# First masks kept, first rows spread by TensorE, later columns turned before they are stored

## The chip, the cores and the metric

The kernel runs on one NeuronCore of one Trainium2 chip. The metric is the device time of one execution in microseconds (us). The engines named here are PE (TensorE, matrix products; PEld is its weight load), DVE (VectorE), ACT (ScalarE), POOL (GpSimd) and SP (SyncE, which here only issues transfers).

## What is computed

`x` is (2708, 256), `adj` is (2708, 2708) with about 0.6% of its entries nonzero. The reference, cut to what matters here:

```python
h   = layernorm(x)
A   = adj with its diagonal set to zero
node_support = A @ h                                   # support stage
for each of 3 heads:                                   # attention stage
    e_plus, e_minus = leaky_relu(of (A > 0) @ hW and (A < 0) @ hW)
    att = where(A > 0, e_plus[None, :], NEG_INF); att = where(A < 0, e_minus[None, :], att)
    edge_support += (softmax(att, axis=1) * A) @ (h @ W[head])
x = x + diag * gru(node_support, h) + diag * gru(edge_support / 3, h)   # GRU stage
x = x + mixture_of_experts(layernorm(x))                                # FFN stage
```

## The kernel before

The 2708 rows are padded to 22 tiles of 128 (`NT = 22`, `NP = 2816`). The stages run one after another: norm, support, attention, GRU, FFN.

**Support stage.** For each tile `t` of 128 rows of the adjacency, a tile (128 x 2816) is loaded into one of two slots of `a_ring`, DVE clears the diagonal and writes the positive mask `pos` in bfloat16 (L494), ACT and DVE split the tile into a high and a low part, and PE forms the products. Two slots `pos[:, u]` are used in turn, so each mask is overwritten two tiles later. The engines' code has the first three tiles written out and the rest in a loop. When it ends, SP has loaded tile 0 again (L412), and DVE has made its mask again in `mask` (L532).

**Attention stage.** The output's rows are cut into 6 chunks of 452 columns (`CW`, `NCK`) of the transposed problem. A row of the attention needs a logit's shift and a scale for each head, 6 numbers per row. They come from *row sums*: for each tile of 128 rows, the mask of the tile (DVE L983) is multiplied with a table (PE L1094, 22 matmuls, `row_sums`), and DVE picks shift and scale from the result into `cols[:, t]` (`pick`, L988 to L997). There they stand as columns, one row of the problem on each partition. The products need them as rows, the same in all partitions. So each tile's columns are stored to `row_scratch` in DRAM by a transfer of 4-byte elements (SP L835, `store_cols`, each waiting for the one before), and for each chunk one transfer reads 6 rows of 452 back, broadcast to all partitions, into `rows[c % 2]` (SP L844, `load_rows`). Chunk `c` needs the tiles up to `TG * (c + 1) - 1`, with `TG = 4`.

The work of a chunk is 22 *units* `j`. For each unit ACT makes three sigmoids from `rows` (L935, `exps`), DVE multiplies them with the adjacency block `adj` (L1007, `weights`), ACT casts the result to a high part (L942, `high`), DVE forms the low part (L1023, `low`), and PE runs 18 matmuls of 452 columns (`products`: L1108 and L1112 on the high part, L1118 on the low part). Unit 21 is short: 6 matmuls. After a chunk's last unit, DVE scales the 6 sums out of `psA` in two steps (`scaled`, L1013), and PE projects them with the heads' weights into `psX` (`project`, L1133 to L1138). All of this is one list of *items* `s`, units and scaled steps, with the two scaled steps of chunk `c` placed after the first two units of chunk `c + 1` (`LATE = 2`).

The order on each engine is written out by hand from that list. In item `s`: ACT does `high(s)` and then `exps(s + 3)`; DVE does the first step (weights or scaled) of item `s + 2` and then `low(s)`; PE does the products of `s`, with `project` before unit 2. `w_hi` and `w_lo` have three slots, so `high(s)` waits until PE has finished item `s - 3`. The queues are in order: what stands behind a waiting instruction waits too. The sums of the next chunk's tiles are placed by `sums_at`: at units 6, 9, 12 and 15 on PE; their mask one item earlier and their `pick` one item later on DVE; the load of tile `t + 2` one item later on SP (L829) and the clearing of its diagonal on POOL (L895); `store_cols` two items later, and `load_rows` behind the chunk's last store.

Ahead of chunk 0 the sums of tiles 0 to 3 run alone: DVE makes masks 1 to 3, PE sums, DVE picks, SP stores four times, then loads the rows.

## Time and profile before

| | us |
|---|---|
| median of three executions | 1378.5 |
| lowest, highest | 1377.21, 1382.23 |
| the profiled execution | 1377.42 |
| its span in the trace | 1375.8 |
| PE busy in the span | 1173.3 (85%) |
| DVE busy | 925.5 (67%) |
| ACT busy | 732.1 (53%) |
| POOL busy | 116.9 (8%) |
| mean granted clock of PE | 0.927 of full speed |

A line of the timeline gives the start, the time it covers, engine, source line, operation, the tile written and the tiles read, how many instructions it merges, and in brackets the idle time ahead of it and what ended that. A merged line covers all its instructions. Times in all views count from the start of the span. The span and the time of the same execution differ by 1.6 us, which lie around the span.

### The profile page before, as it was taken

How to read it: one execution, taken by the hardware profiler on the slowest of the kernel's cores; microseconds unless marked ns; L12 is line 12 of the kernel's file. 1: busy time of each engine (PE TensorE's matmuls, PEld its weight loads, DVE VectorE, ACT ScalarE, POOL GpSimd, SP SyncE). 2: the span in 40 equal slices, each digit the busy share in tenths (PEclk: the TensorE clock that was granted, in tenths of full speed). 3: DMA queues.
4: the chain of work that ended last, by engine and by line, in shares of the span. 5: the costliest groups of instructions: out<-in, count | busy, mean ns of one | idle time of the engine just before them, and what ended most of it. 6: DMA issues, size and time to landing. Idle time of an engine off the chain costs nothing. (4 is left out here: it accounts for less than half of the span.)

```text
span 1375.8 us, 17246 instructions
## 1 busy us (share of the span) xinstructions
PE 1173.3 (85%) x6285; PEld 1016.1 (74%) x6285; DVE 925.5 (67%) x1180; ACT 732.1 (53%) x940; POOL 116.9 (8%) x108
## 2 busy tenths in 40 slices
PE   5799999414996997997989799999399999759995
PEld 5788888314885986986878689898278888548884
DVE  5566666515786786795967678886256665755766
ACT  2466666206655764864754577685243332236664
POOL 1100000200010000100000001010000000030323
PEclk9999999756998998999999899999699999869998
DMA  6255555513552373374156224420231110010001
GB/s 235 88 184 183 183 183 183 227 41 88 132 126 88 97 159 102 104 133 129 48 132 126 87 57 107 131 81 7 81 130 46 46 46 23 9 69 1 21 25 38
DMA packets 65924, 136.78 MB, mean 99 GB/s; under 512 B 22370, under 2 KB 52834, under 8 KB 60226
## 3 DMA queue, kind: packets, MB, share of 16 engines
q1 hardware_dynamic: 55714, 90.77, 24.4%
q10 hardware_dynamic: 7536, 36.91, 7.5%
q0 software_dynamic: 2608, 8.26, 1.7%
q8 instruction: 37, 0.61, 0.2%
q14 instruction: 29, 0.24, 0.1%
HBM read 124.31 MB, written 11.60 MB: 99 GB/s over the span
## 5 line engine op out<-in xcount | busy, mean ns | idle before, releaser
L935 ACT ACTIVATE logit<-a_rows,ecol 128x452 f32<-128x452 f32 x396 | 236.7, 662 | 112.7 <-DMA a_rows<-row_scratch 112.7
L1108 PE MATMUL a_psA<-a_w_hi,h_mov 128*128 128x452 f32 x792 | 217.5, 386 | 91.8 <-ACT a_w_hi L942 75.6
L942 ACT CAST a_w_hi<-logit 128x1356 fp32r<-128x1356 f32 x144 | 190.6, 1326 | 170.3 <-PE a_psA L1118 134.0
L1007 DVE TENSOR_TENSOR logit<-logit,a_adj 128x1356 f32<-128x1356 f32 x132 | 208.2, 1577 | 93.2 <-ACT logit L935 80.3
L1108 PEld LDWEIGHTS a_psA<-a_w_hi,h_mov 128*128 128x128 f32 x792 | 153.6, 198 | 112.3 <-issue 57.6
L1023 DVE TENSOR_TENSOR a_w_lo<-logit,a_w_hi 128x1356 fp32r<-128x1356 f32 x138 | 218.2, 1581 | 18.3 <-ACT a_w_hi L942 18.3
L1112 PE MATMUL a_psA<-a_w_hi,h_mov 128*128 128x452 f32 x756 | 202.4, 377 | 0.0
L1118 PE MATMUL a_psA<-a_w_lo,h_mov 128*128 128x452 f32 x756 | 180.6, 376 | 3.9 <-DVE a_w_lo L1023 3.9
L558 PE MATMUL s_psS<-h_mov,s_hi 128*128 128x512 f32 x462 | 170.6, 408 | 3.4 <-DVE s_hi L499 3.4
L1118 PEld LDWEIGHTS a_psA<-a_w_lo,h_mov 128*128 128x128 f32 x756 | 146.7, 194 | 17.5 <-DVE a_w_lo L1023 4.3
L1112 PEld LDWEIGHTS a_psA<-a_w_hi,h_mov 128*128 128x128 f32 x756 | 148.4, 196 | 13.9
L559 PE MATMUL s_psS<-h_mov,s_lo 128*128 128x256 f32 x462 | 131.0, 284 | 0.0
L558 PEld LDWEIGHTS s_psS<-h_mov,s_hi 128*128 128x128 f32 x462 | 88.1, 191 | 23.0 <-issue 3.5
L559 PEld LDWEIGHTS s_psS<-h_mov,s_lo 128*128 128x128 f32 x462 | 88.1, 191 | 0.0
L496 DVE TENSOR_TENSOR s_lo<-a_ring,s_hi 128x2688 fp32r<-128x2688 f32 x22 | 65.1, 2959 | 21.0 <-ACT s_hi L435 21.0
L435 ACT CAST s_hi<-a_ring 128x2816 fp32r<-128x2816 f32 x22 | 56.1, 2550 | 22.6 <-DVE a_ring L490 22.6
L2454 PE MATMUL f_psO<-f_w,f_hid_hi 128*128 128x512 f32 x176 | 64.4, 399 | 4.0 <-DVE f_hid_lo L2316 2.9
L2316 DVE TENSOR_TENSOR f_hid_lo<-f_hid,f_hid_hi 128x512 fp32r<-128x512 f32 (+1 forms) x48 | 37.2, 779 | 38.2 <-ACT f_hid_hi L2234 38.2
L1846 ACT ACTIVATE r_n<-r_t,r_b 128x512 f32<-128x512 f32 (+1 forms) x24 | 16.5, 688 | 85.0 <-DVE r_t L1920 85.0
L1983 PE MATMUL r_psR<-r_hi,r_w_hi 128*128 (+2 forms) x96 | 37.4, 390 | 22.7 <-DVE r_lo L1907 22.5
L439 ACT ACTIVATE s_negpart<-a_ring 128x2816 bf16<-128x2816 f32 x22 | 56.0, 2544 | 0.0
L895 POOL TENSOR_TENSOR a_ring<-a_ring,notid 128x128 f32<-128x128 f32 x21 | 19.0, 906 | 394.3 <-DMA a_ring<-in_adj_t 394.3
(253 smaller groups left out, 1868.7 us busy)
## 6 DMA issues: line engine op xcount, KB each, us to landing
a_ring<-in_adj_t SPq DMA_DIRECT2D x24, 1408.0 KB, 8.4
a_adj<-in_adj_f SPq DMA_DIRECT2D x132, 226.0 KB, 2.6
a_ring<-in_adj_t ACTq DMA_DIRECT2D x20, 1408.0 KB, 5.9
a_rows<-row_scratch SPq DMA_DIRECT2D x6, 1356.0 KB, 6.9
a_ring<-in_gru_w SPq DMA_DIRECT2D x4, 768.0 KB, 5.0
normedT_scratch<-n_hT POOLq DMA_DIRECT2D x11, 256.0 KB, 2.4
r_x<-in_x_tiles SPq DMA_DIRECT2D x1, 2816.0 KB, 10.6
supportT_scratch<-s_sT POOLq DMA_DIRECT2D x21, 128.0 KB, 2.2
```

The source lines that it names most:

```text
L435: act.copy(hi[:, u], a_ring[:, u]).then_inc(hi_done, 1)
L496: dve.tensor_tensor(lo[:, u, 0:TAIL], a_ring[:, u, 0:TAIL], hi[:, u, 0:TAIL].bitcast(F32), ALU.subtract)
L558: pe.matmul(psS[:, u, :], hi[:, u, b], h_mov[:, j, :], start=(j == 0), stop=False)
L559: pe.matmul(psS[:, u, 0:D], lo[:, u, b], h_mov[:, j, 0:D], start=False, stop=False)
L935: last = act.activation(w[:, s % WS, hd], rows[c % 2][:, hd], ACT.Sigmoid, bias=ecol[:, j, hd:hd + 1])
L942: act.copy(w_hi[:, s % SS], w[:, s % WS]).then_inc(hi_done, 1)
L1007: dve.tensor_tensor(w[:, s % WS], w[:, s % WS], a, ALU.mult).then_inc(w_done, 1)
L1023: dve.tensor_tensor(w_lo[:, s % SS], w[:, s % WS], w_hi[:, s % SS].bitcast(F32), ALU.subtract).then_inc(lo_done, 1)
L1108: last = pe.matmul(psA[:, HEADS * d + hd, 0:CW], h_mov[:, j, high], w_hi[:, q, hd], start=(j == 0), stop=tail)
L1112: pe.matmul(psA[:, HEADS * d + hd, 0:CW], h_mov[:, j, low], w_hi[:, q, hd], start=False, stop=False)
L1118: last = pe.matmul(psA[:, HEADS * d + hd, 0:CW], h_mov[:, j, d * P:(d + 1) * P], w_lo[:, q, hd], start=False, stop=False)
L2454: pe.matmul(psO[:, q, :], hid_hi[:, e, cols], w2[:, e, :], start=(e == 0), stop=False)
```

## The change

1. The support stage writes the masks of tiles 0 to 3 into four places of `logit`, which is free then, and they stay there. The first five tiles are written out in the code, and the loop starts at tile 5. The attention stage's first four sums read these masks; DVE makes no mask for them.
2. At the end of the support stage SP loads tiles 4 and 5, and tile 0 isn't loaded and masked again. At the start of the attention stage tiles 1 to 5 are no longer loaded.
3. The rows of chunk 0 don't pass through DRAM. For tile `t` PE multiplies each column of `cols[:, t]`, broadcast over 128 columns, with the identity: 6 matmuls in float32, 24 in all (`spread_row`). ACT copies the results from `psA` to `rows[0]`.
4. For the later chunks, the columns of a whole chunk (4 tiles; 5 for chunk 1; 2 for chunk 5) are transposed by one PE instruction (`turn_cols`), copied by ACT to `colsT`, and stored as rows of 128 elements, one transfer for each tile with no wait between them. Then the rows are loaded as before. The place of the turn is three items after the last sums (`turned_at`): unit 18 of chunk 0, unit 15 of chunks 1 to 3, unit 9 of chunk 4.
5. The first of the next-but-one chunk's tiles is summed at unit 21 (chunks 0 to 3), between the last unit and the next chunk. In chunks 1 to 4 the sums at 6, 9 and 12 are then for the remaining tiles.
6. The two scaled steps stand one behind the other on DVE, ahead of the low part of the next chunk's unit 0.
7. Loads of tiles on SP and their clearing on POOL come one item earlier. The tables `v` and `v_rest` are in `rows`, and the raw weights `gw_raw` at the end of `logit`. POOL clears the attention stage's semaphores in the GRU stage.

The core of the diff:

```diff
@@ support_stage
+        def mask_of(t, u):
+            return sh["first_masks"][t] if isinstance(t, int) and t < TG else pos[:, u]
-            sp.dma_start(a_ring[:, 0], adj_t[0]).then_inc(adj_here, 16)
+            for u in range(2):
+                ...
+                sp.dma_start(a_ring[:, u], adj_t[TG + u]).then_inc(adj_here[u], 16)
-            dve.tensor_scalar(sh["mask"][:], a_ring[:, 0], 0.0, None, ALU.is_gt).then_inc(sh["mask_done"], 1)
@@ attention_stage
-    def sums_at(s, shift=0):
+    def turned_tiles(c):
+        return range(TG * c - (c == 1), tiles_of(c)[-1] + 1)
+    def sums_at(s):
         c, j = unit_of.get(s, (NCK, 0))
+        if j == NT - 1 and c + 2 < NCK:
+            return TG * (c + 2)
+        k = (j - 6) // 3 + (c > 0)
+        if c + 1 < NCK and j >= 6 and j % 3 == 0 and k < len(tiles_of(c + 1)):
+            return TG * (c + 1) + k
+    turned_at = {sums_item[tiles_of(c)[-1]] + 3: c for c in range(1, NCK)}
@@ sync
-            def store_cols(t):
-                sp.wait_ge(cols_done, t + 1)
-                if t:
-                    sp.wait_ge(cols_out, 16 * t)
-                sp.dma_start(row_dram[:, t * P:(t + 1) * P].rearrange("h p o -> p h o"), ...
+            def store_cols(c):
+                sp.wait_ge(colsT_done, c)
+                for k, t in enumerate(turned_tiles(c)):
+                    sp.dma_start(row_dram[:, t * P:(t + 1) * P],
+                                 colsT[2 * HEADS * k:2 * HEADS * (k + 1), :]).then_inc(cols_out, 16)
@@ scalar
+            for t in tiles_of(0):
+                act.wait_ge(spread_done, t + 1)
+                i = slice(t * P, min((t + 1) * P, CW))
+                act.copy(rows[0][:, :, i], spread_in(t)[:, :, 0:i.stop - i.start]).then_inc(row0_set, 1)
...
                 if s + AHEAD_E in unit_of:
                     exps(s + AHEAD_E)
+                if s in turned_at:
+                    act.wait_ge(cols_turned, c)
+                    act.copy(colsT[0:n, :], psX[0:n, 0, 256:256 + P]).then_inc(colsT_done, 1)
@@ vector
-                if s + AHEAD_W < ITEMS - KD:
+                if s + AHEAD_W < ITEMS - KD and scaled_of.get(s + AHEAD_W, (0, 0))[1] == 0:
                     first_step(s + AHEAD_W)
+                    if s + AHEAD_W in scaled_of:
+                        first_step(s + AHEAD_W + 1)
@@ tensor
+                for k in range(2 * HEADS):
+                    last = pe.matmul(spread_in(t)[:, k, 0:n], cols[:, t, k:k + 1].to_broadcast([P, P]), ident[:, 0:n], ...
+            def turn_cols(c):
+                pe.wait_ge(cols_done, ts[-1] + 1)
+                pe.transpose(psX[0:n, 0, 256:256 + P], cols[:, ts[0]:ts[-1] + 1]..., ident[:]).then_inc(cols_turned, 1)
-            for t in tiles_of(0):
-                row_sums(t)
+            for t in range(TG + 2):
+                if t < TG:
+                    row_sums(t)
+                if t >= 2:
+                    spread_row(t - 2)
```

Where instructions move. First PE at the start of the attention stage, before the change; `a_vt` is the table of the sums, `psX` their result:

```order
L1143 MATMUL a_psX<-ident,a_low_high 6x128
L1145 MATMUL a_psX<-a_spread_diag,ones 128x6
L1094 MATMUL a_psX<-a_vt,mask 128x252 x22
L1094 MATMUL a_psX<-a_vt,a_mask 128x252 x22
L1094 MATMUL a_psX<-a_vt,mask 128x252 x22
L1094 MATMUL a_psX<-a_vt,a_mask 128x252 x22
L1108 MATMUL a_psA<-a_w_hi,h_mov 128x452 x3
```

The same place after it:

```order
L1180 MATMUL a_psX<-ident,a_low_high 6x128
L1182 MATMUL a_psX<-a_spread_diag,ones 128x6
L1110 MATMUL a_psX<-a_vt,logit 128x252 x66
L1121 MATMUL a_psA<-ident,a_cols 128x128 x6
L1110 MATMUL a_psX<-a_vt,logit 128x252 x22
L1121 MATMUL a_psA<-ident,a_cols 128x128 x12
L1121 MATMUL a_psA<-ident,a_cols 128x68 x6
L1144 MATMUL a_psA<-a_w_hi,h_mov 128x452 x3
```

The masks are read from `logit`, and 24 spreading matmuls stand behind the sums, in front of the first product.

Next ACT around the turn of chunk 0, at items 18 and 19; L935 is L941 now, and L942 is L948. Before:

```order
L942 CAST a_w_hi<-logit 128x1356
L935 ACTIVATE logit<-a_rows,ecol 128x452 x3
L942 CAST a_w_hi<-logit 128x1356
L935 ACTIVATE logit<-a_rows,ecol 128x452 x3
L942 CAST a_w_hi<-logit 128x1356
```

After:

```order
L948 CAST a_w_hi<-logit 128x1356
L941 ACTIVATE logit<-a_rows,ecol 128x452 x3
L985 COPY a_colsT<-a_psX 30x128
L948 CAST a_w_hi<-logit 128x1356
L941 ACTIVATE logit<-a_rows,ecol 128x452 x3
```

The copy out of PSUM, which waits for PE's transpose behind item 18, stands ahead of the cast of item 19.

Last DVE at the change from chunk 0 to chunk 1; `a_psA` is what the scaled steps read. Before:

```order
L1007 TENSOR_TENSOR logit<-logit,a_adj 128x1356
L1020 TENSOR_TENSOR a_w_hi<-logit,a_w_hi 32x1356
L1013 TENSOR_TENSOR logit<-a_psA,a_rows 128x1356
L1023 TENSOR_TENSOR a_w_lo<-logit,a_w_hi 128x1356
L1013 TENSOR_TENSOR logit<-a_psA,a_rows 128x1356
L1023 TENSOR_TENSOR a_w_lo<-logit,a_w_hi 128x1356
```

After:

```order
L1000 TENSOR_SCALAR mask<-a_ring 128x2816
L1024 TENSOR_TENSOR logit<-logit,a_adj 128x1356
L1037 TENSOR_TENSOR a_w_hi<-logit,a_w_hi 32x1356
L1030 TENSOR_TENSOR logit<-a_psA,a_rows 128x1356 x2
L1040 TENSOR_TENSOR a_w_lo<-logit,a_w_hi 128x1356
L1005 TENSOR_REDUCE a_zs<-a_psX 128x84
```

Both scaled steps come ahead of the low part, a mask ahead of the last unit, and a `pick` behind.

## Rows read from the trace of the kernel before

**Rows 1.** Waits, 321 to 985 us: who waited for whom, total, times, longest.

```profile
ACT logit L935 <- DMA a_rows<-row_scratch: 112.7, 5, 57.4
...
PE a_psA L1108 <- ACT a_w_hi L942: 75.6, 5, 46.5
...
DVE logit L1007 <- POOL a_adj L902: 5.4, 1, 5.4
```

**Rows 2.** Timeline of PE, start of the attention stage.

```profile
262.89 4.87 PE L1094 MATMUL a_psX<-a_vt,mask 128*128 128x252 bf16 x22 [9.14 <-DVE a_vt L1057]
...
278.76 2.66 PE L1094 MATMUL a_psX<-a_vt,a_mask 128*128 128x252 bf16 x22
327.97 1.47 PE L1108 MATMUL a_psA<-a_w_hi,h_mov 128*128 128x452 f32 x3 [46.55 <-ACT a_w_hi L942]
```

**Rows 3.** Timeline of SP's transfer queue, same stretch.

```profile
274.55 31.92 SPq L835 DMA_DIRECT2D row_scratch<-a_cols  x4
314.30 0.36 SPq L844 DMA_DIRECT2D a_rows<-row_scratch  x1
```

**Rows 4.** Timeline of ACT: two copies out of PSUM, and exps that waited for rows.

```profile
248.28 0.37 ACT L460 COPY s_sT<-s_psT 128x256 f32<-128x256 f32 x1 [0.99 <-PE s_psT L569]
...
321.45 5.17 ACT L935 ACTIVATE logit<-a_rows,ecol 128x452 f32<-128x452 f32 x9 [57.39 <-DMA a_rows<-row_scratch]
...
419.17 1.79 ACT L935 ACTIVATE logit<-a_rows,ecol 128x452 f32<-128x452 f32 x3 [14.15 <-DMA a_rows<-row_scratch]
...
895.19 0.89 ACT L948 COPY a_esT<-a_psX 128x904 f32<-128x904 f32 x1
```

**Rows 5.** Timeline of DVE: first and last operation of one pick.

```profile
274.44 0.39 DVE L988 TENSOR_REDUCE a_zs<-a_psX 128x84 f32<-128x252 f32 x1
...
275.93 0.18 DVE L997 RECIPROCAL a_cols<-a_zm 128x3 f32<-128x3 f32 x1
```

**Rows 6.** Timeline of PE: four float32 matmuls as eight instructions; one transpose.

```profile
30.24 1.71 PE L333 MATMUL n_psU<-n_wa,n_hT 128*128 128x6 f32 x8
...
252.08 0.38 PE L1143 MATMUL a_psX<-ident,a_low_high 128*6 128x128 f32 x1 [2.93 <-DVE a_low_high L1029]
```

**Rows 7.** Timeline of PE, chunk 0 to 1: items 18, 19, 20, 21, first projection.

```profile
407.12 0.77 PE L1108 MATMUL a_psA<-a_w_hi,h_mov 128*128 128x452 f32 x3
...
410.78 0.78 PE L1108 MATMUL a_psA<-a_w_hi,h_mov 128*128 128x452 f32 x3
...
422.23 1.50 PE L1108 MATMUL a_psA<-a_w_hi,h_mov 128*128 128x452 f32 x3 [7.60 <-ACT a_w_hi L942]
...
428.66 1.39 PE L1108 MATMUL a_psA<-a_w_hi,h_mov 128*128 128x452 f32 x6
...
442.53 0.37 PE L1133 MATMUL a_psX<-a_w_hi,a_gw 128*128 128x452 f32 x1
```

**Rows 8.** DMA issues: size of one, median us from issue to landing.

```profile
a_rows<-row_scratch SPq DMA_DIRECT2D x6, 1356.0 KB, 6.9
...
supportT_scratch<-s_sT POOLq DMA_DIRECT2D x21, 128.0 KB, 2.2
...
row_scratch<-a_cols SPq DMA_DIRECT2D x22, 3.0 KB, 9.1
```

**Rows 9.** Timeline of PE, chunk 1 to 2: item 20, first projection.

```profile
533.91 1.50 PE L1108 MATMUL a_psA<-a_w_hi,h_mov 128*128 128x452 f32 x3 [6.82 <-ACT a_w_hi L942]
...
554.10 0.37 PE L1133 MATMUL a_psX<-a_w_hi,a_gw 128*128 128x452 f32 x1
```

**Rows 10.** Timeline of PE, chunk 4 to 5, whose rows came in time.

```profile
871.80 0.85 PE L1108 MATMUL a_psA<-a_w_hi,h_mov 128*128 128x452 f32 x3 [1.82 <-DVE logit L1013]
...
874.67 0.88 PE L1108 MATMUL a_psA<-a_w_hi,h_mov 128*128 128x452 f32 x3 [1.41 <-DVE logit L1013]
```

**Rows 11.** Windows: busy us and instructions of each engine; PEclk, DMA share, GB/s.

```profile
871.00:875.00 4.00, 1.79 (x8) 1.36 (x9) 4.00 (x4) 3.79 (x6) 0.00 (x0) 1.00 0.79 303
```

**Rows 12.** Timeline of PE in chunk 3, behind the sums at unit 9.

```profile
719.17 2.63 PE L1118 MATMUL a_psA<-a_w_lo,h_mov 128*128 128x452 f32 x6 [3.90 <-DVE a_w_lo L1023]
```

More of the change, by code:

```diff
@@ L94, in build @@
         adj_t_here = keep.enter_context(nc.semaphore("adj_t_here"))
-        adj_here = keep.enter_context(nc.semaphore("adj_here"))
+        adj_here = [keep.enter_context(nc.semaphore(f"adj_here{u}")) for u in range(2)]
         chunk0_here = keep.enter_context(nc.semaphore("chunk0_here"))
@@ L112, in build @@
             )
+            flat = shared["logit"][:].rearrange("p h n -> p (h n)")
+            half = NP // 2
+            shared["first_masks"] = [flat[:, half * t:half * (t + 1)].bitcast(BF16) for t in range(TG)]
             with ExitStack() as sums:
@@ L520, in _ @@
             prepare(1, 1)
-            for t in (1, 2):
+            for t in (1, 2, 3, 4):
                 turn(t, t % 2)
-            with dve.Fori(1, NT // 2 - 1) as i:
+            with dve.Fori(2, NT // 2 - 1) as i:
                 turn(2 * i + 1, 1)
@@ L922, in _ @@
                         fix_adj(NT * c + j)
-                t = sums_at(s, 1)
-                if t is not None and t + 2 < NT and t >= TG:
-                    fix_tile(t + 2)
+                if s in sums_item.values() and sums_at(s) + 2 < NT:
+                    fix_tile(sums_at(s) + 2)
         @block.scalar
@@ L1078, in _ @@
                 low(s)
-                t = sums_at(s, -1)
-                if t is not None:
-                    make_mask(t)
-                t = sums_at(s, 1)
-                if t is not None:
-                    pick(t)
+                if s in sums_before:
+                    make_mask(sums_before[s])
+                if s in sums_after:
+                    pick(sums_after[s])
         @block.tensor
@@ L1088, in row_sums @@
             def row_sums(t):
-                pe.wait_ge(mask_done, t + 1)
+                if t >= TG:
+                    pe.wait_ge(mask_done, t - TG + 1)
+                m = sh["first_masks"][t] if t < TG else mask[t % 2][:]
                 if t >= 2:
@@ L1093, in row_sums, with spread_row @@
                     r = slice(0, P if j < NT - 1 else CROWS)
-                    last = pe.matmul(psX[:, t % 2, 0:3 * NV], mask[t % 2][r, j * P:(j + 1) * P],
+                    last = pe.matmul(psX[:, t % 2, 0:3 * NV], m[r, j * P:(j + 1) * P],
                                      vt[r, j].rearrange("p q c -> p (q c)"), start=(j == 0), stop=(j == NT - 1))
                 last.then_inc(z_done, 1)
+            def spread_row(t):
+                pe.wait_ge(cols_done, t + 1)
+                n = min(P, CW - t * P)
+                if t >= HEADS:
+                    pe.wait_ge(row0_set, t - HEADS + 1)
+                for k in range(2 * HEADS):
+                    last = pe.matmul(spread_in(t)[:, k, 0:n], cols[:, t, k:k + 1].to_broadcast([P, P]), ident[:, 0:n],
+                                     start=True, stop=True)
+                last.then_inc(spread_done, 1)
+            def turn_cols(c):
+                ts = turned_tiles(c)
+                pe.wait_ge(cols_done, ts[-1] + 1)
+                if c > 1:
+                    pe.wait_ge(colsT_done, c - 1)
+                n = len(ts) * 2 * HEADS
+                pe.transpose(psX[0:n, 0, 256:256 + P], cols[:, ts[0]:ts[-1] + 1].rearrange("p t c -> p (t c)"),
+                             ident[:]).then_inc(cols_turned, 1)
             def products(c, j):
@@ L1155, in _ @@
                     products(c, j)
-                    t = sums_at(unit_no(c, j))
-                    if t is not None:
-                        if t in (tiles_of(c + 1)[0], tiles_of(c + 1)[0] + 1) and c:
+                    s = unit_no(c, j)
+                    if s in turned_at:
+                        turn_cols(turned_at[s])
+                    if s in sums_item.values():
+                        turns = [turned_at[i] for i in turned_at if i <= s]
+                        if turns:
+                            pe.wait_ge(colsT_done, max(turns))
+                        if c and j < NT - 1:
                             pe.wait_ge(esT_done, c)
-                        row_sums(t)
+                        row_sums(sums_at(s))
             for d in range(KD):
@@ L2025, in _ @@
             natural(LAST, GSIZE[LAST])
+        @block.gpsimd
+        def _(pool):
+            pool.sem_clear(range(released[0], released[1] + 1))
 def ffn_stage(nc, ident, eps, a_ring, x1, stats, wr_in, br_in, w1_in, b1_in, w2_in, b2_in,
```

120 lines of the change are left out of this document (55 added, 65 removed).

## The prediction

> **What bounds the kernel now.** I read the page first: PE is busy 85% of the span, so time can only be won where PE stands still or runs at half clock, and it has its widest hole where the attention stage starts. The waits of that stage [rows 1] name one cause: ACT's exps wait 112.7 us in five waits for `a_rows`, the transfer that brings the broadcast rows, and PE waits 75.6 us in five waits for ACT's casts. One of the five is the start (46.5 us of PE, 57.4 of ACT), the other four are the changes from chunk 0 to 1, 1 to 2, 2 to 3 and 3 to 4. The change from 4 to 5 is not among them: only two tiles are summed there and the rows are in time. So the kernel is bound by PE inside a chunk, and by the way of six numbers per row through DRAM at the start and at four changes.
>
> At the start the sums are done when PE's fourth group ends at 281.4 [rows 2]. Then four stores are issued one after another over 32 us, the load goes out at 314.30 [rows 3], ACT begins at 321.45 [rows 4], and PE's first product at 327.97.
>
> At a change [rows 7]: PE runs out of items at the end of item 19, at 414.63 (422.23 less 7.60), because ACT stands in the exps of the next chunk's unit 0, with the casts of items 20 and 21 behind them. The rows come at 419.17 [rows 4], PE goes on 3.06 later.
>
> **1. The start.** PE's first sums begin at 262.89 whatever the change does: they wait for the table. They took 4.87 us at half clock, later groups 2.66 [rows 2]. Now nothing separates them: 262.9 + 4.9 + 3 x 2.6 = 275.6. A pick takes 1.7 us (274.44 to 276.11) [rows 5] and two `psX` slots are there, so the picks of tiles 0 to 2 hide beside PE's sums, and the last is done before its spread is due. The spreads are 24 matmuls in float32. The nearest row is a float32 product with 128 x 128 weights: four matmuls are eight instructions in 1.71 us, 0.2 each [rows 6]. So one tile is 12 x 0.2 = 2.4 and four are 9.7: PE ends at 285.3. ACT's copies are of 768 elements a partition, between 0.37 for 256 and 0.89 for 904 [rows 4]; all but the last (408 elements, 0.5) hide beside the next spread. ACT starts its exps at about 285.8 instead of 321.45: **-35.7 us**. From there to the first product the same work follows, 6.5 us, and PE starts at half clock again as it does now (1.47 for three matmuls against 0.77 to 0.78 later [rows 2, 7]). The bounds: 0.2 a matmul (one pass) gives 4.9 us less; 0.38 an instruction, the single transpose of rows 6, gives 8.5 more. I take 0.2 an instruction, since shape and type agree.
>
> The DVE masks taken out (three at the start, one in the support stage), the tile loads and POOL's clearing were beside other work or in this same hole. POOL's low part of the projection weights, which ACT also waits for, was done before the first store went out, so it isn't last now either.
>
> **2. What a turn costs.** `high(s)` now runs as soon as PE ends item `s - 3`, so ACT is nearly three items ahead. At a turn, ACT's copy waits for a transpose behind PE's products of the same item. Behind it on ACT stand the cast of the next item and the exps after it; DVE's low part and PE wait for that cast. So PE is drained: transpose 0.38 [rows 6], copy at most 0.37 [rows 4], cast 1.3 (3.06 less exps 1.79): **2.0 us** each. Then ACT needs 1.3 + 1.8 = 3.1 us for an item and PE 3.7 (407.12 to 410.78 [rows 7]), so the lead returns and no second gap follows. No row shows the bounds better: at least 1.3 for the cast alone, at most the 3.9 of a late low part [rows 12].
>
> **3. When the rows come.** Let T be PE's end of the item with the turn. Copy done at T + 0.7; 4 issues of 0.38 (0.36 for the one alone [rows 3]) = 1.5, or 5 for chunk 1 = 1.9; landing L; then the load, 6.9 [rows 8]. For L the rows of the trace lie far apart: 9.1 us for today's store of 3 KB in 4-byte elements, 2.2 for a store of 128 KB in runs of 512 bytes [rows 8]. The new stores are runs of 512 bytes, so I take 2.2: rows at T + 11.4 (T + 11.8 for chunk 1). The Trainium skill, "DMA: Bandwidth & Descriptors", section "Rules for kernel authors", says that a last dimension that isn't contiguous becomes one descriptor per element; by that rule the new stores lose what makes today's slow, and the sum stays as it stands. The row of 9.1 taken as it is would make it 29 us more, the first rival below.
>
> **4. Change 0 to 1.** The turn is at item 18, T = 410.78. Before, T to the first projection took 442.53 - 410.78 = 31.75. After: rows at T + 11.8, PE starts item 20 3.06 later at T + 14.9. Item 20 ran at half clock, 6.43 (422.23 to 428.66) [rows 7]; the same again: 21.3. Short unit 21, 1.4: 22.7. The new sums, 2.6: 25.3; meanwhile DVE does both scaled steps (the first lets PE go on 1.82 after unit 21 [rows 10], the second follows at once), so the gaps of 1.82 and 1.41 that rows 10 shows are filled. Two units, 7.4: 32.7. **+1.0 us**: the extra tile is inside it, and the wait for rows isn't shorter here.
>
> **5. Changes 1 to 2, 2 to 3, 3 to 4.** The last sums are now at unit 12 and the turn at 15. PE has four items between turn and item 20: it wants item 20 at T + 2.0 + 4 x 3.7 = 16.8, so the rows are wanted at T + 13.7 and come at 11.4: 2.3 us of slack, no idle. Before, from the end of item 19 to the first projection: 554.10 - (533.91 - 6.82) = 27.0 [rows 9], and 28.1 and 27.8 at the other two. After: 3.7 + 1.4 + 2.6 + 7.4 = 15.1, plus 0.5 because DVE has a mask more and delivers unit 21 late, plus the turn 2.0, less the sums no longer at unit 15, 2.6: 15.0. Three times: 82.9 - 45.0 = **-37.9 us**.
>
> **6. Change 4 to 5.** Turn +2.0, the gap of 1.41 gone (scaled steps together), one tile of sums fewer (-2.6): **-2.0 us**.
>
> **7. Queues passed.** On SP the blocks of store and load stand between loads of `adj`, four slots deep, as today. On POOL a tile's clearing waits for its load with the diagonal blocks behind it. That cost 5.4 us of DVE once, in chunk 3 [rows 1], and 3.9 of PE plus half a clock for a unit [rows 12]. One item earlier, the block that is behind it is that of unit `s + 3`: in chunk 3 again (unit 12), and now in chunk 2 (unit 9), where DVE has the wait for the sums to hide it. **+0.5**, between 0 and 6.5.
>
> **The sum** against the profiled execution: 1377.4 - 35.7 + 1.0 - 37.9 - 2.0 + 0.5 = 1303.3. That execution is 1.1 us below the median of the three, so I say **1304.0** against 1378.5.
>
> **Rivals.**
> - *The stores stay slow.* If a store lands after 9.1 us, whatever its runs (the label for it is today's size, 3 KB), the rows are 6.9 later: change 0 to 1 +6.9; the next three lose the slack and pay 4.6 of idle and 2.7 for a unit at half clock (6.43 - 3.7), +22. 1333. For it: it is the row of the same tile. Against: the shape differs.
> - *The turns cost clock.* If the gap of 2.0 us drops PE to the lower level for a unit, five times 2.7: 1318. For it: after 7.60 idle and then short gaps a unit ran at half clock [rows 7]. Against: at the change 4 to 5 gaps of 1.82 and 1.41 within 4 us left the granted clock at 1.00 [rows 10, 11]. The Trainium skill, "TensorE: Matmul & The Clock Gate", section "A second HAM failure mode: psum-queue depth-cycling", says that frequent short idle spells between groups of matmuls make the clock swing; by it the time would be this rival's, 1318, and the window of rows 11 speaks against it for a single spell.
> - *Stores land one behind another* (this one is slower than before). Five stores in series at 9.1 each: rows of chunk 1 at T + 53.1, 41.3 later; the next three at T + 44.1, 30.4 idle and 2.7 clock each; chunk 5 still has ten units of cover. +141: 1445. It decides from about 5.2 us per store in series (17 stores less 14 us against the 75 won). For it: today's four at the start take 32 us in a row [rows 3]; against: the code makes each wait for the one before, the new code doesn't.
> - *The start is won only in part*, because spreads cost as much an instruction as the single transpose (+8.5): 1312. Or the passes are cheaper and the wait at change 0 to 1 shorter: down to 1295.
> - *It does less than it says*: something else holds the rows of chunk 0, such as the loads of the first blocks. With the whole hole left it would be 1340. These loads stood behind tile loads that are gone, so I give it little.
>
> **How the numbers follow.** Forecast with its small terms (1295 to 1313) 0.62; clock 0.12; slow stores 0.11; lower than 1295 0.08; less than it says 0.04; series 0.03. The range 1290 to 1323 holds the first two and part of the others. A difference of 0.5% (7 us) is about what can be told from no change. All cases but the last lie more than that below: faster 0.96, same 0.01, slower 0.03.
>
> **What would show it.** Start: ACT's first exps near 286, four groups of sums without idle between, spreads of 2.4 us. Turns: PE idle of 2.0 ahead of items 19 or 16, ended by ACT's cast, with clock 1.00. Rows: stores landing in about 2.2; exps waiting for `a_rows` once, in chunk 0, PE idle about 9 there; at the next three, no wait of PE on ACT and no gap on the scaled steps. It would be wrong if the load of the rows took over 9 us beside the loads of `adj`, or if ACT, waiting at the turn, left PE more than one gap.

## The result, and the profile after

| | before | after |
|---|---|---|
| median | 1378.97 us (4 runs, 1377.21 to 1382.23) | 1289.63 us (4 runs, 1288.01 to 1292.55) |
| ratio, 95% interval | 1 | 0.935 (0.933 to 0.938) |
| profiled execution, its span | 1377.42, 1375.8 | 1288.01, 1286.3 |
| mean granted clock of PE | 0.927 | 0.960 |

The change takes 89 us off where 75 were forecast: 1289.6 for 1304.0, 0.4 below the lower end of the range. Between marks that both traces have, the span divides like this. Marks are PE's first tile of sums, its first product, the first projection of each chunk, the first matmul of the GRU stage, and the end; the working of the last column is the prediction's.

| from, to | before | after | difference | forecast |
|---|---|---|---|---|
| start, first sums | 262.89 | 261.93 | -0.96 | 0 |
| first sums, first product | 65.08 | 25.00 | -40.08 | -35.7 |
| first product, projection of chunk 0 | 114.56 | 115.02 | +0.46 | +1.0 |
| chunk 0, chunk 1 | 111.57 | 98.62 | -12.95 | -12.6 |
| chunk 1, chunk 2 | 112.62 | 99.81 | -12.81 | -12.6 |
| chunk 2, chunk 3 | 119.18 | 102.89 | -16.29 | -12.6 and +0.5 |
| chunk 3, chunk 4 | 95.02 | 93.07 | -1.95 | -2.0 |
| chunk 4, chunk 5 | 81.79 | 81.79 | 0 | 0 |
| projection of chunk 5, GRU | 31.70 | 27.25 | -4.45 | 0 |
| GRU, end | 381.34 | 380.94 | -0.40 | 0 |

**The start.** PE's timeline of the changed kernel, the stretch of [rows 2]:

```profile
261.93 9.66 PE L1110 MATMUL a_psX<-a_vt,logit 128*128 128x252 bf16 x66 [8.88 <-DVE a_vt L1074]
271.52 1.60 PE L1121 MATMUL a_psA<-ident,a_cols 128*128 128x128 f32 x12
272.96 2.65 PE L1110 MATMUL a_psX<-a_vt,logit 128*128 128x252 bf16 x22
275.54 4.24 PE L1121 MATMUL a_psA<-ident,a_cols 128*128 128x128 f32 x36
286.93 1.47 PE L1144 MATMUL a_psA<-a_w_hi,h_mov 128*128 128x452 f32 x3 [7.15 <-ACT a_w_hi L948]
```

Three tiles of sums, a spread, the fourth tile and three spreads follow each other without a gap. The 36 instructions of the last three spreads take 4.24: 0.12 each, not 0.2 (the last twelve have 68 columns; the twelve of the first spread took 1.60, 0.13 each). The hole of 46.55 ahead of the first product is 7.15 now. ACT, same place, against [rows 4]:

```profile
279.81 0.50 ACT L971 COPY a_rows<-a_psA 128x408 f32<-128x408 f32 x1 [0.49 <-PE a_psA L1121]
280.40 2.92 ACT L941 ACTIVATE logit<-a_rows,ecol 128x452 f32<-128x452 f32 x5
```

**The change from chunk 0 to 1.** PE, against [rows 7]:

```profile
370.44 0.27 PE L1131 MATMUL a_psX<-ident,a_cols 128*30 128x128 f32 x1
372.27 0.89 PE L1144 MATMUL a_psA<-a_w_hi,h_mov 128*128 128x452 f32 x3 [1.57 <-ACT a_w_hi L948]
...
384.07 1.50 PE L1144 MATMUL a_psA<-a_w_hi,h_mov 128*128 128x452 f32 x3 [7.84 <-ACT a_w_hi L948]
...
390.55 1.50 PE L1144 MATMUL a_psA<-a_w_hi,h_mov 128*128 128x452 f32 x6 [0.47 <-DVE a_w_hi L1037]
391.89 2.66 PE L1110 MATMUL a_psX<-a_vt,mask 128*128 128x252 bf16 x22
...
401.95 0.37 PE L1170 MATMUL a_psX<-a_w_hi,a_gw 128*128 128x452 f32 x1
```

The turn costs 372.27 - 370.44 = 1.83, of it 1.57 idle. Item 20 still waits 7.84 and starts at half clock. SP's queue and ACT tell how the rows come:

```profile
371.02 2.04 SPq L855 DMA_DIRECT2D row_scratch<-a_colsT  x5
374.62 0.40 SPq L863 DMA_DIRECT2D a_rows<-row_scratch  x1
```

```profile
370.75 0.26 ACT L985 COPY a_colsT<-a_psX 30x128 f32<-30x128 f32 x1 [10.76 <-PE a_psX L1131]
370.91 1.31 ACT L948 CAST a_w_hi<-logit 128x1356 fp32r<-128x1356 f32 x1
381.01 1.23 ACT L941 ACTIVATE logit<-a_rows,ecol 128x452 f32<-128x452 f32 x2 [8.79 <-DMA a_rows<-row_scratch]
```

Five stores are issued in 2.04 and have all landed 1.56 later, when the load goes out. One behind the other at the 2.2 assumed they would have taken 11; so either they run side by side or each takes far less. The exps start at T + 10.6 (T is 370.44 here).

**The change from chunk 1 to 2** (PE, against [rows 9]). Between the turn's gap and the projection nothing waits any more:

```profile
470.77 0.89 PE L1144 MATMUL a_psA<-a_w_hi,h_mov 128*128 128x452 f32 x3 [1.57 <-ACT a_w_hi L948]
...
489.29 1.38 PE L1144 MATMUL a_psA<-a_w_hi,h_mov 128*128 128x452 f32 x6
490.51 2.66 PE L1110 MATMUL a_psX<-a_vt,mask 128*128 128x252 bf16 x22
493.10 0.88 PE L1144 MATMUL a_psA<-a_w_hi,h_mov 128*128 128x452 f32 x3
...
500.57 0.37 PE L1170 MATMUL a_psX<-a_w_hi,a_gw 128*128 128x452 f32 x1
```

The waits, 321 to 985 us, against [rows 1], and the transfers (KB of one, median us to landing), against [rows 8]:

```profile
ACT a_colsT L985 <- PE a_psX L1131: 53.8, 5, 10.8
...
PE a_psA L1144 <- ACT a_w_hi L948: 15.7, 6, 7.8
...
DVE logit L1024 <- POOL a_adj L910: 13.0, 3, 6.4
...
ACT logit L941 <- DMA a_rows<-row_scratch: 8.8, 1, 8.8
```

```profile
a_adj<-in_adj_f SPq DMA_DIRECT2D x132, 226.0 KB, 2.5
a_ring<-in_adj_t SPq DMA_DIRECT2D x20, 1408.0 KB, 6.1
...
a_rows<-row_scratch SPq DMA_DIRECT2D x5, 1356.0 KB, 6.3
```

The 112.7 us that ACT waited for rows in five places are 8.8 in one, the change 0 to 1. PE's six waits for ACT there are that one and five turns of 1.57. New is ACT's 53.8 at the turns: it is ahead of PE and stands there for the transpose. DVE's wait for POOL went from 5.4 in one to 13.0 in three. `a_ring` is the tile load; its row of before, which counts four loads more, is:

```profile
a_ring<-in_adj_t SPq DMA_DIRECT2D x24, 1408.0 KB, 8.4
```

### The profile page after: what moved, and what is told of

Same layout as the page of the kernel before. It is cut to its first block and busy times, and to the rows that moved or that the text cites. A ratio compares the mean times of both kernels' runs of the same rounds, so it can differ in the third digit from the quotient of the medians.

```text
span 1286.3 us, 17325 instructions
## 1 busy us (share of the span) xinstructions
PE 1159.7 (90%) x6338; PEld 1005.3 (78%) x6338; DVE 911.3 (71%) x1175; ACT 734.2 (57%) x949; POOL 110.7 (9%) x105
## 5 line engine op out<-in xcount | busy, mean ns | idle before, releaser
L948 ACT CAST a_w_hi<-logit 128x1356 fp32r<-128x1356 f32 x144 | 190.6, 1324 | 120.1 <-PE a_psA L1154 82.1
L941 ACT ACTIVATE logit<-a_rows,ecol 128x452 f32<-128x452 f32 x396 | 236.7, 661 | 8.9 <-DMA a_rows<-row_scratch 8.8
L1144 PE MATMUL a_psA<-a_w_hi,h_mov 128*128 128x452 f32 x792 | 209.5, 374 | 25.1 <-ACT a_w_hi L948 22.8
L1148 PE MATMUL a_psA<-a_w_hi,h_mov 128*128 128x452 f32 x756 | 197.8, 370 | 0.0
L1144 PEld LDWEIGHTS a_psA<-a_w_hi,h_mov 128*128 128x128 f32 x792 | 148.7, 191 | 43.2 <-ACT a_w_hi L948 18.0
L1154 PE MATMUL a_psA<-a_w_lo,h_mov 128*128 128x452 f32 x756 | 176.9, 370 | 2.9 <-DVE a_w_lo L1040 2.8
L1154 PEld LDWEIGHTS a_psA<-a_w_lo,h_mov 128*128 128x128 f32 x756 | 143.0, 190 | 16.9 <-DVE a_w_lo L1040 4.7
L1148 PEld LDWEIGHTS a_psA<-a_w_hi,h_mov 128*128 128x128 f32 x756 | 144.1, 191 | 13.1
L2279 ACT ACTIVATE f_hid<-f_psT,f_b 128x512 f32<-128x512 f32 (+1 forms) x48 | 31.3, 652 | 32.6 <-PE f_psT L2493 32.5
## 6 DMA issues: line engine op xcount, KB each, us to landing
r_x<-in_x_tiles SPq DMA_DIRECT2D x1, 2816.0 KB, 11.8
```

Source lines behind the costliest of these rows:

```text
L941: last = act.activation(w[:, s % WS, hd], rows[c % 2][:, hd], ACT.Sigmoid, bias=ecol[:, j, hd:hd + 1])
L948: act.copy(w_hi[:, s % SS], w[:, s % WS]).then_inc(hi_done, 1)
L1144: last = pe.matmul(psA[:, HEADS * d + hd, 0:CW], h_mov[:, j, high], w_hi[:, q, hd], start=(j == 0), stop=tail)
L1148: pe.matmul(psA[:, HEADS * d + hd, 0:CW], h_mov[:, j, low], w_hi[:, q, hd], start=False, stop=False)
L1154: last = pe.matmul(psA[:, HEADS * d + hd, 0:CW], h_mov[:, j, d * P:(d + 1) * P], w_lo[:, q, hd], start=False, stop=False)
```

## The experiments

The runs were made in three groups, the first and third on one chip, the second on another, each with its own runs of the kernel before. That kernel took 1389.5, 1382.6 and 1391.0 in them (1379.0 beside the changed kernel's first runs). The changed kernel was run again in the second group alone, where it took 1291.1; on the chip of the first and third it was not run unaltered. So I compare variants with the changed kernel (1289.6 and 1291.1, here 1290) by time and by the marks above, not by the ratio.

**Control: the changed kernel again.**

> The changed kernel itself once more, as the control of this group of runs, since the kernel before took some 10 us more beside the last group than beside the changed kernel's first runs. Expected: its ratio to the kernel before again near 0.935.

1291.06 us against 1382.64, ratio 0.9345 (0.9327 to 0.9362). Between the marks it differs from the first trace by 1.1 at most. These 1.1 lie between the projections of chunks 3 and 4 (94.17 for 93.07). PE, behind the short unit at the change 4 to 5, idles 1.82 in both; here the half clock followed it, there it did not. First this run, then the changed kernel's first trace:

```profile
786.00:792.00 6.00, 4.18 (x14) 3.70 (x14) 5.86 (x4) 4.84 (x8) 0.00 (x0) 0.72 0.29 111
```

```profile
786.00:792.00 6.00, 4.17 (x19) 2.98 (x18) 5.28 (x4) 5.42 (x8) 0.00 (x0) 1.00 0.35 138
```

**Chunk 0 without the spread.**

```diff
-                if t >= 2:
-                    spread_row(t - 2)
...
+            turn_cols(0)
             pe.wait_ge(gw_lo, 1)
...
+            store_cols(0)
+            load_rows(0)
```

> The changed kernel, but chunk 0's rows are not spread by TensorE: its four tiles of sums are turned by one transpose, copied, stored as rows in four transfers and loaded again, as the other chunks' rows are. The first masks stay kept. My theory (the start was won by three things: no wait for masks, stores of rows in place of stores of single elements, and the spread): without the spreads the last pick ends near 275.9, the rows arrive 10.6 us behind it (what the change of chunk 0 to 1 showed), so the first exps start near 287 instead of 280.4 and the kernel takes 6 to 7 us more than the changed one, about 1296. Rival (the spread is what won the start, so that a path through memory costs what it cost before): exps near 321 again, about 1330.

1291.7 us. PE and SP's queue:

```profile
276.93 0.28 PE L1129 MATMUL a_psX<-ident,a_cols 128*24 128x128 f32 x1 [1.80 <-DVE a_cols L1012]
292.41 1.09 PE L1142 MATMUL a_psA<-a_w_hi,h_mov 128*128 128x452 f32 x2 [15.19 <-ACT a_w_hi L948]
```

```profile
277.58 1.33 SPq L855 DMA_DIRECT2D row_scratch<-a_colsT  x4
279.85 0.40 SPq L863 DMA_DIRECT2D a_rows<-row_scratch  x1
```

The forecast of 6 to 7 was too much. From first sums (262.68) to first product it is 29.73 instead of 25.00: the spread is worth 4.7 here, of a start that was shortened by 40.1. From there to the projection of chunk 0 it is 1.7 less: the turn of chunk 1 then has four tiles and not five, and PE waits 6.54, not 7.84. The rival falls.

**Chunk 0 without the spread, stored as columns.**

```diff
-            store_cols(0)
+            for t in tiles_of(0):
+                sp.wait_ge(cols_done, t + 1)
+                sp.dma_start(row_dram[:, t * P:(t + 1) * P].rearrange("h (p o) -> p h o", o=1),
+                             cols[:, t].rearrange("p (h o) -> p h o", o=1),
+                             allow_slow_non_contiguous=True).then_inc(cols_out, 16)
```

> As the run without spreads, but the rows of chunk 0 go out as four stores of single elements (from the columns, each when its pick is done, none waiting for another), and come back by the same load; the turn and its copy stay, unused. Theory (the run with stores of single elements: five of them took 27 us from first issue to the load, 5.4 each, one behind the other): four of them from 268.7 on end near 291, the first product starts some 43 us behind the first sums where it is 25.0 in the changed kernel: +18, about 1308. Rival (each costs what it cost before, near 10 us in a chain): first product 62 us behind the first sums, +37, about 1327. If they run side by side: +9, about 1298.

1303.24 us, +12 to the control, where +18 was expected.

```profile
268.78 7.82 SPq L878 DMA_DIRECT2D row_scratch<-a_cols  x4
290.68 0.36 SPq L863 DMA_DIRECT2D a_rows<-row_scratch  x1
```

Issued as each pick ends, four stores need 21.9 us up to the load: one behind the other, 5.5 each. First sums to first product is 40.98 (expected: 43). With that the 40.1 us of the start come apart: 4.7 for the spread, 11.3 for rows in place of unchained element stores (40.98 - 29.73), and 24.1 for what is left of the kernel before (65.08 - 40.98), which these runs don't divide further: its chain of waits from store to store, and its waits for masks.

**Chunks 1 to 5 stored as columns.**

```diff
-                    sp.dma_start(row_dram[:, t * P:(t + 1) * P],
-                                 colsT[2 * HEADS * k:2 * HEADS * (k + 1), :]).then_inc(cols_out, 16)
+                    sp.dma_start(row_dram[:, t * P:(t + 1) * P].rearrange("h (p o) -> p h o", o=1),
+                                 cols[:, t].rearrange("p (h o) -> p h o", o=1),
+                                 allow_slow_non_contiguous=True).then_inc(cols_out, 16)
```

> The changed kernel with one thing undone: for chunks 1 to 5 the columns are stored as single elements, 4 bytes each, from the columns themselves, five (or fewer) transfers issued behind each other at the place where the rows' stores stand; transpose, copy and all waits stay. My prediction's rival price (9.1 us to landing, side by side): rows 8 us later at each change; the first change loses 8, the three next ones have some 3 us to spare and lose near 5 each, together +22, about 1312. If the transfers of a queue run one behind the other (5 times 9.1): +36 and three times +33, about 1425. If the form of the store does not matter for landing (2 us for both): no difference, 1290. Also: if the small packets of such stores were what made tile loads slow (8.4 us median before, 6.1 after), the tile loads go back above 7 here; if not, they stay near 6.

1365.58 us: +75, between the two forecasts. PE at the change 0 to 1:

```profile
409.23 1.50 PE L1145 MATMUL a_psA<-a_w_hi,h_mov 128*128 128x452 f32 x3 [32.90 <-ACT a_w_hi L949]
```

SP issued the five stores from 371.13 on and the load at 399.14: 28.0, or 5.6 each, in series. So element stores that follow each other do land one behind another, as that rival had it, but at 5.6 and not at 9.1 each; what the 9.1 of a chained store hold besides was not taken apart. The 75 are not a share of the change's 89. At the first three changes this variant is slower than the kernel before (138.76, 115.37 and 117.61 against 114.56, 111.57 and 112.62), since the change issues a chunk's stores in a row where the kernel before issued them three units apart. The new order pays only with the new form. The tile loads did not get slower (6.2) with these stores, which stand at the turns.

**The same stores beside the tile loads.**

```diff
+                if s - 1 in sums_item.values():
+                    t = sums_at(s - 1)
+                    sp.wait_ge(cols_done, t + 1)
+                    if t > TG:
+                        sp.wait_ge(spare_out, 16 * (t - TG))
+                    sp.dma_start(sh["spare"][:, t * P:(t + 1) * P].rearrange("h p o -> p h o"),
+                                 cols[:, t].rearrange("p (h o) -> p h o", o=1),
+                                 allow_slow_non_contiguous=True).then_inc(spare_out, 16)
```

> The changed kernel with eighteen stores added: behind each tile's pick its column goes out once more as single elements, as in the kernel before, into a scratch tensor that nothing reads; the rows still come by the transpose. It measures what such stores do to the transfers beside them. Theory: they are what made the loads of whole mask tiles land 8.4 us after issue before, against 6.1 now; the median goes back above 7.5, GpSimd stands longer at the tile ahead of its work on a_adj, and TensorE's two stalls behind it (0.54 and 2.29) grow by 3 to 5 in all: +4, about 1294 where the changed kernel takes 1290. Rival (the loads land sooner for another reason, their place in the order): median 6.1 and no change, 1290.

1299.48 us, +9. The transfers, and PE in chunk 3 (against [rows 12]):

```profile
a_adj<-in_adj_f SPq DMA_DIRECT2D x132, 226.0 KB, 4.1
a_ring<-in_adj_t SPq DMA_DIRECT2D x20, 1408.0 KB, 6.9
```

```profile
653.08 2.63 PE L1166 MATMUL a_psA<-a_w_lo,h_mov 128*128 128x452 f32 x6 [7.21 <-DVE a_w_lo L1052]
```

Stores of 3 KB whose data nothing reads slow the loads issued beside them: the blocks of `adj` land after 4.1 instead of 2.5 (median), the tiles after 6.9 instead of 6.1. The direction is the theory's, the price twice as high; the tiles' median stayed below the 7.5 expected. The stall in chunk 3 is 7.21 instead of 2.29, and there it is the tile. SP's queue and POOL:

```profile
631.74 0.57 SPq L874 DMA_DIRECT2D attentionT_scratch<-a_esT  x1
...
637.69 0.38 SPq L853 DMA_DIRECT2D a_ring<-in_adj_t  x1
```

```profile
648.82 0.46 POOL L915 TENSOR_TENSOR a_ring<-a_ring,notid 128x128 f32<-128x128 f32 x1 [21.53 <-DMA a_ring<-in_adj_t]
```

POOL clears this tile 11.1 us after its issue, in the changed kernel 6.2 (637.03 to 643.23). But the store of the last chunk's result, too, goes out closer to it, at 631.74 instead of 622.38, since SP now waits for a pick ahead of it. How much of the stall is the small stores and how much this move was not separated.

The Trainium skill, "DMA: Bandwidth & Descriptors", section "Queues, rings and completion order", says that SP and ACT each own one row of rings and that a DMA engine takes the descriptors of a ring in order. The 28.0 us of five stores in the run before agree with that; whether the loads here are held by the ring or by the DMA engines behind it, no run separates.

**POOL's clearing two items later.**

```diff
-                if s in sums_item.values() and sums_at(s) + 2 < NT:
-                    fix_tile(sums_at(s) + 2)
+                if s - 2 in sums_item.values() and sums_at(s - 2) + 2 < NT:
+                    fix_tile(sums_at(s - 2) + 2)
```

> The changed kernel with GpSimd's clearing of a tile's diagonal two items later. Theory: the clearing stands ahead of GpSimd's work on a_adj and waits there for the tile's transfer; DVE's three waits for it (13.0 us) and TensorE's stalls of 0.54 and 2.29 behind them, with 0.7 of half clock, go: -3, about 1287. Rival: the stall moves to the mask that is then late: no change.

1284.28 us, -6. DVE's wait for POOL is gone from the waits. Chunks 0 to 1, 1 to 2 and 2 to 3 now take 98.62, 98.62 and 98.59, where the changed kernel has 98.62, 99.81 and 102.89: the block costs it 5.5 (4.9 in the control), not 3. Of these, 2.8 are the two stalls and 1.7 the half clock behind the longer one (3.4 us at the lower level, where 0.7 were expected for it); for the rest no row shows a cause.

**All four sums inside the chunk.**

```diff
-        if j == NT - 1 and c + 2 < NCK:
-            return TG * (c + 2)
-        k = (j - 6) // 3 + (c > 0)
+        k = (j - 6) // 3
```

> The changed kernel without the tile of sums at the change of chunk: all four tiles at items 6, 9, 12, 15 of the chunk ahead, so that the turn of chunks 2 to 4 comes three items (11 us) later, as that of chunk 1 does. Theory: each of the changes 1 to 2, 2 to 3 and 3 to 4 then waits for its rows as the change 0 to 1 does; there the wait costs 7.84 us idle, 0.47 behind it and some 2 us of half clock, 10.2 in all (what the run with chunk 1's sums three items early won). Three times 10.2: +31, about 1320 where the changed kernel takes 1289.6. Rival: the tile of sums at the change buys nothing, since the rows' path of 10.6 us is hidden by the items in flight: within 2 us of the changed kernel.

1325.47 us: +34 to the control, of the same group. PE at the change 1 to 2:

```profile
493.38 1.50 PE L1142 MATMUL a_psA<-a_w_hi,h_mov 128*128 128x452 f32 x3 [5.91 <-ACT a_w_hi L946]
502.52 0.85 PE L1142 MATMUL a_psA<-a_w_hi,h_mov 128*128 128x452 f32 x3 [1.82 <-DVE logit L1028]
510.41 0.37 PE L1168 MATMUL a_psX<-a_w_hi,a_gw 128*128 128x452 f32 x1
```

From the projection of chunk 0 on, the marks are 10.8, 9.8, 13.2 and 2.7 us further apart. The tile at the change buys two things: the turn three items earlier, and something for PE to do while DVE scales (the 1.82, which is there again).

**Chunk 1's sums three items earlier.**

```diff
-        k = (j - 6) // 3 + (c > 0)
-        if c + 1 < NCK and j >= 6 and j % 3 == 0 and k < len(tiles_of(c + 1)):
+        k = (j - 6) // 3 + 1
+        if c + 1 < NCK and j >= (6 if c else 3) and j % 3 == 0 and k < len(tiles_of(c + 1)):
```

> The changed kernel with chunk 1's four tiles of sums at items 3, 6, 9, 12 of chunk 0 instead of 6, 9, 12, 15, and its turn three items (11 us) sooner, as at the other changes. Theory: the 7.84 us that TensorE waits for chunk 1's rows go, and the item behind them runs at full clock: -8, about 1281.6. Rival: mask and tile load of the first tile are not there at item 3, and the wait moves to the front: no change or +1.

1279.87 us, -10. First product to first projection is 103.38 instead of 115.02. 7.84 of the 11.6 are the idle time, the rest is clock: item 20 at full clock, and 1.5 at the start, where the half clock ended sooner in this trace. ACT's wait for rows is 0.9.

**ACT's copy behind the next cast.**

```diff
                 high(s)
-                if s + AHEAD_E in unit_of:
-                    exps(s + AHEAD_E)
-                if s in turned_at:
-                    c = turned_at[s]
+                if s - 1 in turned_at:
+                    c = turned_at[s - 1]
...
+                if s + AHEAD_E in unit_of:
+                    exps(s + AHEAD_E)
```

> The changed kernel with ScalarE's copy of the turned columns placed behind the next item's cast (and the exps of that iteration behind the copy), so that the cast no longer waits for the transpose. Theory: the 1.57 us that TensorE sits idle behind each of the five turns is ScalarE's order (copy 0.26, cast 1.31) and nothing else; all five go, the rows come no later: -7.9 us, about 1281.7. Rival: the idle time moves to the next item, since the exps now come late: no change, about 1289.6.

1284.13 us, -6. No turn has an idle gap any more. So the order on ACT was the cause. At the first turn the gap only lengthened the wait for rows (7.84 to 9.44), since they come no earlier. The four next intervals are 1.33, 0.05, 1.49 and 1.84 shorter: in chunk 2 there are three stalls of 0.6 behind DVE where there was one of 0.54, and they took that turn's gain back, as the rival had it. The rest of the 6 is half clock that ended 1.5 sooner at the start.

**All three together.**

> The changed kernel with three edits: the copy of the turned columns behind the next cast, chunk 1's sums three items earlier, and GpSimd's clearing of a tile's diagonal two items later than now (so that it no longer stands waiting for the tile's transfer ahead of the next work on a_adj). Theory: -7.9 (five turns of 1.57), -10.2 (the wait for chunk 1's rows with its half clock) and -2.8 (TensorE's idle 0.54 and 2.29 behind DVE's waits for GpSimd): -21, near 1269 where the changed kernel takes 1289.6. Rival: the late exps take 2 to 3 us of it back, as in the run with the copy behind the cast, and the clearing was covered: -15, near 1274.

1266.97 us (1264.15 to 1269.32), ratio 0.916 (0.914 to 0.918) to the kernel before of its group: 23 us under the changed kernel (24 under the control of its group), about the sum of the three, 22. PE behind the first turn:

```profile
358.92 0.27 PE L1131 MATMUL a_psX<-ident,a_cols 128*30 128x128 f32 x1
358.94 0.86 PE L1144 MATMUL a_psA<-a_w_hi,h_mov 128*128 128x452 f32 x3
...
378.89 1.51 PE L1144 MATMUL a_psA<-a_w_hi,h_mov 128*128 128x452 f32 x6 [1.29 <-DVE a_w_hi L1037]
```

**The copy behind the exps as well.**

```diff
                 high(s)
+                if s + AHEAD_E in unit_of:
+                    exps(s + AHEAD_E)
                 if s - 1 in turned_at:
```

> The best version so far (copy of the turned columns behind the next cast, chunk 1's sums three items earlier, tiles cleared later; 1267.0) with that copy behind the exps of its iteration too, so that they are no longer late. Theory: DVE's low parts then come in time, and TensorE's stalls of 1.29 and 0.57 behind the turns go: -1.9, about 1265. Rival: the next cast is now the late one: 0 to +8 (five turns of 1.57 back).

1267.28 us (1266.78 to 1269.75), in another group than the version above: the same, where -1.9 was expected. The stalls of 1.29 and 0.57 are 1.36 and 0.74, so the exps' place did not cause them. ACT now waits 7.7 us in four waits for `a_rows` (1.5 in two in the version above): with the turns' gaps gone the rows are wanted as early as they come. That the stalls come from there was not tested by itself.

**The entry of the GRU stage.** ACT and SP there, first in the kernel before:

```profile
985.77 1.28 ACT L1851 ACT_TABLE_LOAD   x1 [12.84 <-ACTq L1180]
```

```profile
983.11 0.33 SPq L1803 DMA_DIRECT2D r_b<-in_gru_b  x1
```

Then in the changed kernel:

```profile
896.74 1.28 ACT L1896 ACT_TABLE_LOAD   x1 [9.96 <-PEq L1225]
```

```profile
896.73 0.33 SPq L1848 DMA_DIRECT2D r_b<-in_gru_b  x1
```

Before, ACT begins 2.66 behind SP; after, and in all its variants, with it. The trace shows nine copies more on ACT ahead of that place (four into `a_rows`, five into `a_colsT`); how much longer the program is there it does not show. The variant makes it seven instructions longer. The edit, to the kernel before:

```diff
-            act.activation(warm[:], sh["eps"][:], ACT.Sigmoid)
+            for k in range(8):
+                act.activation(warm[:, k:k + 1], sh["eps"][:], ACT.Sigmoid)
```

> The kernel before with seven more small activations at the head of ScalarE's program of the attention stage, into bytes that nothing reads, so that everything behind them in that program lies seven instructions further on, as it does in the changed kernel. They run while ScalarE would wait and cost the path nothing. Question: at the entry of the next stage ScalarE began 2.66 us later than SyncE in the kernel before, and 0.01 later in the changed one and in all of its variants. If that is a matter of where the program's parts lie, ScalarE begins with SyncE here too, and the kernel takes 2.7 less than the kernel before (1375.8 where that takes 1378.5); if it comes from what was in flight in the attention stage, it stays 2.66 late and the time is that of before.

```profile
997.53 1.28 ACT L1852 ACT_TABLE_LOAD   x1 [10.37 <-PEq L1181]
```

SP began at 997.52. In its profile ACT is no longer late, and around the entry there are five transfers of the instruction queue q14 where the kernel before has six. From the projection of chunk 5 to the GRU stage it takes 29.24, against 31.70 in the kernel before, with the same granted clock in the projections (0.83 over 976 to 986 here and over 962 to 972 there). So the 2.66 can go without anything else that the change does, and the length of ACT's program is the likely cause. It is not shown: there is one profile of each, from different groups of runs, and the time, 1388.99 against 1390.98, ratio 0.999 (0.997 to 1.001), can't tell 2.7 us from nothing.

## Why the forecast was right and where it was short

The forecast was too small by 15 us and missed its range at the lower end. The steps that failed are terms mis-sized or put at nothing. The largest are the spread of step 1, 0.2 us an instruction taken and 0.12 measured (4.0 us), and the stage behind, which stood at 0 without a row to say so and gave 4.4. In terms of its own chances, what came was the case "lower than 1295", to which it gave 0.08.

- **What bounds the kernel** was read rightly: the rows' way through DRAM. Every hole that the waits showed went as said, and the one wait that was to stay stayed, with 7.84 idle for "about 9".
- **Start, -35.7, was -40.1** (step 1). The mis-sized term is the spread: 0.12 us an instruction for the 0.2 taken from the row with the same shape of weights but 6 columns; four tiles took 5.7, not 9.7. The lower bound, 4.9 less, held it. The sums took 0.4 less, as half clock ended sooner.
- **A turn, 2.0, was 1.83** (step 2), by the order on ACT that the prediction describes. The transpose took 0.27; the 0.38 of rows 6 was measured at half clock (granted 0.50 over 251 to 253). The granted clock stayed up behind 1.57 idle, so the rival "the turns cost clock" falls. The window set against it, rows 11, was weaker than it looked: at the other four changes of the kernel before half clock followed the same pair of gaps (granted 0.50 over 545 to 550, at the change 1 to 2), and a single gap of 1.82 was followed by it in the control.
- **Rows at T + 11.8 came at T + 10.6** (step 3): a load of 6.3, not 6.9, and a copy of 0.26. The stretch with the change 0 to 1 was therefore +0.5, not +1.0.
- **The three changes, -37.9, were -40.5** (step 5). Freed of the block on POOL, the intervals are 98.6 after (the run with the later clearing), and 111.6, 112.6 and an estimated 112.1 before. The 0.5 charged for a late short unit did not come and the turn was cheaper; that is 2.0 of the 2.6, and the rest stays open.
- **The queue on POOL, +0.5, was about -1.6** (step 7): it costs 5.5 after, as the run with the later clearing shows, and an estimated 7.1 before (119.18 less the 112.1 of its neighbours). The prediction priced only the block's place. It took the tile loads as given at the time they had beside the element stores, 8.4 in the median and 6.1 now. That removing these stores helps is shown by the run that puts them back (+9); that it is the whole of the 2.1 is not.
- **The stage behind, 0, was -4.4.** 2.66 is ACT's late start, whose likely cause is the length of ACT's program. Of the rest, 1.6 is half clock in the last projections before (0.83 granted from 962 to 972, 1.00 in the changed kernel's from 877 to 887), which comes and goes between the variants (27.2 to 29.9 for this interval). That part is luck.
- **Change 4 to 5, -2.0, was -1.95** (step 6), and that is luck: in the control it was -0.85, by the half clock behind the gap of 1.82 that stays there, and five of the ten variants have it too.
- **The 1.0 ahead of the sums** has no term. The first sums begin between 261.6 and 263.0 in the variants, so it can't be told from their spread.

The mechanism was right at the start and at the changes, and incomplete on POOL and behind the attention stage. The sum was short by 15.4 in the span: 4.4 at the start, 1.0 ahead of it, 0.5 at the change 0 to 1, 2.6 at the three changes, 2.1 on POOL, 4.4 and 0.4 behind the attention stage. The prediction sets no bound that adds these up, and nearly all of them went the same way.

## What to carry to other kernels

Price a small store by its form and its place in the queue, not by its bytes: here 3 KB in 4-byte elements held the queue for 5.5 us and slowed the loads beside them, the same 3 KB in rows of 512 bytes landed within 2, and one transpose and one copy are all it takes. When such stores go, recheck every transfer that shared their queue. And when an in-order engine must wait for a late result, put what the next item needs ahead of that wait: the best version here does only that, plus two moves of three and two items, and is 23 us faster than the change. Last, repeat a trace before you credit a term of a microsecond: here half clock behind the same gap came in one trace and not in the next.

## What the runs showed of the hardware that was not expected

- Float32 matmuls with 128 columns, their 128 x 128 weights one column broadcast, took 0.12 us an instruction (4.24 for 36, of which 12 have 68 columns), against 0.2 for 6 columns and ordinary weights [rows 6].
- Element stores that don't wait for each other still ran in series: 21.9 us for four, 28.0 for five. Their price also moved between groups: the median landing of the chained ones was 9.1 [rows 8] in the kernel before at 1377 and 11.0 in its padded copy at 1389. The changed kernel repeated within 1.5 us in a group where the kernel before took 3.7 more.
- PE idle for 1.57 (five times, 70 us and more apart) left the granted clock at 1.00; 1.82 left it there in one trace and not in its repeat (1.00 and 0.72 over 786 to 792); 2.29 idle in chunk 3 was followed by a stretch at the lower level (0.81 over 647 to 656), and with 7.84 idle most of the next item ran there.

```profile
470.00:485.00 15.00, 14.23 (x70) 13.10 (x71) 14.12 (x10) 15.00 (x21) 0.00 (x0) 1.00 0.47 155
647.00:656.00 9.00, 8.49 (x34) 7.65 (x35) 8.86 (x13) 5.94 (x9) 0.00 (x0) 0.81 0.17 50
```

  These are windows of the changed kernel, columns as in [rows 11].
- ACT's entry into the next stage was 2.66 us behind SP's in the one profile of the kernel before and 0.01 in that of its copy with seven instructions more on ACT; the cause stays open.
